# A transformer block with a mixture of experts on one core: routing between the shared steps, one set of LayerNorm statistics, and four smaller reorderings

**Trace summary.** The page is one execution under the profiler, slowest core; times in us unless marked ns, Lnnn a source line. Parts: engine busy times, 40 slices in busy tenths (PEclk is TensorE's granted clock), DMA queues, the critical chain, the costliest instruction groups (busy, mean ns, idle before and its releaser), DMA issues.

```text
span 1032.5 us, 19755 instructions
## 1 busy us (share of the span) xinstructions
PE 931.4 (90%) x6654; PEld 738.0 (71%) x6655; DVE 611.4 (59%) x1444; ACT 319.2 (31%) x634; POOL 369.3 (36%) x481
## 2 busy tenths in 40 slices
PE   3799998999999899999989976999999999999996
PEld 2478767777876777787677765999996655555554
DVE  5466677777677667767766536525443544554454
ACT  3143234233323423342342333435442111111110
POOL 2042332333233233323323230652003665556653
PEclk9699999999999999999999977999999999999999
DMA  6121231221213122131312114799212222222221
GB/s 173 22 42 31 83 73 31 56 59 35 67 41 71 30 54 57 33 69 41 71 21 56 49 51 163 151 199 240 65 41 87 83 90 86 83 81 81 86 82 36
DMA packets 67708, 76.72 MB, mean 74 GB/s; under 512 B 9873, under 2 KB 53586, under 8 KB 67666
## 3 DMA queue, kind: packets, MB, share of 16 engines
q1 hardware_dynamic: 59682, 55.64, 22.4%
q0 software_dynamic: 7984, 20.53, 6.9%
HBM read 45.79 MB, written 21.96 MB: 66 GB/s over the span
## 4 chain that ended last, share of the span: by engine, by line
PE 58%; DVE 14%; POOL 11%; issue 10%; ACT 4%; DMA 2%; DVEq 0%; POOLq 0%; SPq 0%; ACTq 0%
PE bank L1179 12%; PE bank L1180 11%; PE bank L1181 11%; PE bank L1203 6%; PE bank L1223 4%; PE bank L1226 4%; PE bank L1244 3%; PE bank L1486 3%; POOL x2b L485 3%; DMA x3t<-scratch_xt 2%; PE bank L1503 2%; DVE st L813 1%; POOL sx L490 1%; ACT y2t_x L574 1%; POOL hh L490 1%
## 5 line engine op out<-in xcount | busy, mean ns | idle before, releaser
L1486 PE MATMUL bank<-ew,qt 128*128 x312 | 140.6, 593 | 0.8 <-ACT qt L673 0.6
L813 DVE TENSOR_TENSOR st<-bank,cs 128x512 f32<-128x512 f32 x128 | 83.3, 683 | 37.9 <-PE bank L1203 37.9
L1179 PE MATMUL bank<-y2t_hi,w_hi 128*128 128x256 f32 x256 | 77.5, 303 | 22.0 <-DVE y2t_lo L854 22.0
L1486 PEld LDWEIGHTS bank<-ew,qt 128*128 128x128 f32 x312 | 56.3, 190 | 57.2 <-issue 57.2
L440 POOL TENSOR_TENSOR ht_lo<-ht_x,ht_hi 128x512 fp32r<-128x512 f32 x64 | 81.6, 1306 | 0.7 <-ACT ht_hi L598 0.7
L1179 PE MATMUL bank<-sx_hi,sgu_hi 128*128 128x256 f32 x256 | 75.1, 293 | 7.0 <-DVE sx_lo L972 4.9
L1503 PEld LDWEIGHTS bank<-ew,st 128*128 128x128 f32 x312 | 59.2, 190 | 25.9 <-issue 19.9
L1179 PE MATMUL bank<-w_hi,ht_hi 128*128 128x256 f32 x256 | 77.6, 303 | 0.0
L1503 PE MATMUL bank<-ew,st 128*128 x312 | 73.8, 379 | 1.5 <-DVE st L1112 1.5
L1180 PE MATMUL bank<-sx_hi,sgu_lo 128*128 128x256 f32 x256 | 74.6, 292 | 0.0
L1181 PE MATMUL bank<-sx_lo,sgu_hi 128*128 128x256 f32 x256 | 74.6, 291 | 0.0
(11 more groups left out here) (210 smaller groups left out, 2449.2 us busy)
## 6 DMA issues: line engine op xcount, KB each, us to landing
qx<-q_hl SPq DMA_DIRECT2D x128, 64.0 KB, 2.4
xin<-in_L_attn_inputs SPq DMA_DIRECT2D x16, 256.0 KB, 2.7
xr<-in_L_attn_inputs SPq DMA_DIRECT2D x16, 256.0 KB, 3.1
scratch_hy<-hh SPq DMA_DIRECT2D x16, 256.0 KB, 2.2
scratch_xn<-xm SPq DMA_DIRECT2D x16, 256.0 KB, 2.6
scratch_xt<-x3t SPq DMA_DIRECT2D x16, 256.0 KB, 3.0
x3t<-scratch_xt SPq DMA_DIRECT2D x16, 256.0 KB, 4.9
ew<-in_L_ffn_rt_gate SPq DMA_DIRECT2D x8, 512.0 KB
```

Source lines behind the costliest of these rows:

```text
L813: nc.vector.tensor_tensor(st[j % 4][:, :, :], (S0, S1)[j % 2][:, :].rearrange("p (h n) -> p h n", h=G), causal.rearrange("p (a n) -> p a n ...
L1179: mm(dst, a[0], b[0], start=start, stop=False)
L1486: ins = mm(bank[2 * par + a][:, :], xst[par][:, c, :], w[:, c, :], start=(c == 0), stop=(c == KC - 1))
```

**Old kernel.**

- measured time, median of 3: 1030.05 us
- profiled execution's own time: 1034.5 us
- its span: 1032.5 us
- busy PE, DVE, ACT, POOL: 931.4, 611.4, 319.2, 369.3 us

**Reference program.**

```python
x = x + LN(attn(LN(x)))     # outer LayerNorms: eps 1e-5, no scale
x = x + LN(ffn(LN(x)))

def attn(x0):               # inner LayerNorms: eps 1e-6, with scale and bias
    x = LN1(x0);  q, k, v = x @ wq, x @ wk, x @ wv          # 16 heads of 16
    # causal linear attention: phi(a) = relu(a) + 0.001
    o = phi(q) . cumsum(phi(k) v^T) / (phi(q) . cumsum(phi(k)))
    x = o @ wo + x0
    return x + gelu(LN2(x) @ w1 + b1) @ w2 + b2             # MLP 1024

def ffn(x):
    logits = x @ gate_w                                     # 8 experts
    top_id, score = argmax(logits), sigmoid(max(logits))
    shared = swiglu(x; sh_gate, sh_up, sh_down)             # inner width 512
    routed = swiglu(x * score; weights of expert top_id)    # inner width 512
    return shared + routed
```

**Change tried.**

- The second of two LayerNorms in a row (outer, then inner LN1) takes its statistics from those of the first: `z` is made straight from the input with the factor `rz = (var + EPS_Z) ** -0.5`, and the constant `(1 + EPS_INNER) ** -0.5` is folded into the scale. The five operations of the second statistics on VectorE and GpSimd go, and `z` no longer reads `xn`.
- The router's logits are computed with the tokens as the stationary operand, so that they come out with tokens on partitions; the copy `lt` and its transposition go. In full steps they move behind the second transposition of the attention output.
- TensorE transposes `z2` before the last two blocks of the previous MLP's `w2` product, not after.
- GpSimd makes `ht_l` before the reciprocal root of the last LayerNorm (`rsqrt("h")`), not after.
- Shared step 1's gate product moves ahead of the last logits, from its own buffer `x3_1`; shared step 1's activation goes before the routing chain, shared step 2's into it behind its fifth operation, shared step 3's behind it. Expert e is loaded at shared step e + 2, not e - 1.
- In the routed stage VectorE makes the next tile's activation before, not after, it closes the previous tile.

```diff
 # GpSimd, attention step
-                    rsqrt("x", eps_o, s_["lnx"], 6 * (k + 1) + 4, s_["rs_x"], k + 1)
+                    rsqrt_x(k + 1)
                 if b:
                     rsqrt("y", eps_o, s_["lny"], 14 * (k - 2) + 5, s_["rs_y"], k - 2)
-                if b:
-                    rsqrt("h", eps_o, s_["lny"], 14 * (k - 2) + 12, s_["rs_h"], k - 2)
                 if m:
                     for j in range(4):
...
-                if ahead:
-                    rsqrt("n", eps_i, s_["lnn"], 6 * (k + 1) + 4, s_["rs_n"], k + 1)
+                if b:
+                    rsqrt("h", eps_o, s_["lny"], 14 * (k - 2) + 12, s_["rs_h"], k - 2)
+            def rsqrt_x(k):
+                var = lns["x"][1][:, :, 1].rearrange("p (a u) -> p a u", a=1).to_broadcast([P, 2, 2])
+                pool.wait_ge(s_["lnx"], 8 * k + 4)
+                nc.gpsimd.tensor_tensor(ve_xz[:, :, :], var, eps_x[:, :, :], ALU.add).then_inc(s_["rs_x"], 1)
+                pool.wait_ge(s_["rs_x"], 2 * k + 1)
+                nc.gpsimd.tensor_tensor(rs_xz[:, :, :], ve_xz[:, :, :], half_x[:, :, :], ALU.pow).then_inc(s_["rs_x"], 1)
 # VectorE, attention step
                     state(k, 1)
-                    if b:
-                        turn_logits()
                     if ahead and late(k, 1):
-                        ca = in_norm(ca, k + 1, 1 - par)
+                        in_z(ca, k + 1, 1 - par)
                     norm(k, 0)
                     if ahead and late(k, 1):
-                        in_z(ca, k + 1, 1 - par)
+                        in_norm(ca, k + 1, 1 - par)
                     if b:
                         keep_logits()
                     norm(k, 1)
 # VectorE, drain step 17 and routing
                     if not m:
+                        x3_lo(1, 1, x3_1)
                         sh_act(0, 0)
                         sh_act_lo(0, 0, 3)
+                        split_lo(sd, sd_raw, 6)
                 if b and not f:
-                    turn_logits()
+                    if not m:
+                        x3_lo(2, 0)
                     keep_logits()
...
+            sh_act(1, 1)
+            sh_act_lo(1, 1, 3)
             c = Chain(dve, s_["route"], 0, 0)
...
             assert c.n == 5
+            sh_mid(2, 0)
             dve.wait_ge(s_["route_pe"], 1)
...
-            sh_act(1, 1)
-            x3_lo(2, 0)
-            sh_act_lo(1, 1, 3)
+            sh_mid(3, 1)
 # VectorE, routed tile
                 r_sum(t - 1, i, n)
                 r_att(t, 1 - n % 2)
+                r_act(t + 1, n % 2)
                 r_out(t - 1, i, j, n)
-                r_act(t + 1, n % 2)
 # TensorE
-                if f and b:
-                    w2_part(1, range(TAIL, MLP // P)).then_inc(s_["pe_w2"], 1)
                 if m:
...
                     turn(two(R1), z2).then_inc(s_["pe_y2t"], 1)
+                if f and b:
+                    w2_part(1, range(TAIL, MLP // P)).then_inc(s_["pe_w2"], 1)
...
                 def logits():
                     pe.wait_ge(s_["x3t_done"], k - 1)
-                    for c in range(KC):
-                        ins = mm((R1 if m else Y)[0:E, 0:STEP], gw_s[:, c, :], x3t[par][:, c, :], start=(c == 0), stop=(c == KC - 1))
+                    for u in range(2):
+                        for c in range(KC):
+                            ins = mm(U[:, LG + u * E:LG + (u + 1) * E], x3t[par][:, c, tok(u)], gw_s[:, c, :],
+                                     start=(c == 0), stop=(c == KC - 1), skip_group_check=True)
                     ins.then_inc(s_["pe_log"], 1)
...
                     x3_turn()
+                    if not m:
+                        sh_gate(1, 0, 1)
                     logits()
-                    logits_turn(k)
...
+            pe.wait_ge(s_["w_lo"], 6)
+            sh_out(0, 0)
+            sh_gate(2, 1, 0)
             pe.wait_ge(s_["route"], 5)
             hot = rt[0][:, :, :].rearrange("p t e -> p (t e)")
             mm(bank[6][:, 0:NT * E], strict, hot, start=True, stop=True)
             mm(bank[6][:, NT * E:2 * NT * E], ones, hot, start=True, stop=True).then_inc(s_["route_pe"], 1)
-            sh_gate(1, 0, 1)
-            pe.wait_ge(s_["w_lo"], 6)
-            sh_out(0, 0)
-            sh_gate(2, 1, 0)
             sh_out(1, 1)
 # SyncE, shared step
-                if ahead:
+                if s + 3 < NS:
                     hold(sp, s_["sx_lo"], s + 2)
                     sh_load(s + 3, 1 - par)
-                if expert:
-                    expert_load(s + 1)
+                if s == E:
+                    sp.wait_ge(s_["w_lo"], 6)
+                if 2 <= s < 2 + E:
+                    expert_load(s - 2)
                 sh_store(s, par)
```

More of the change, by code:

```diff
@@ L39 @@
 EPS_OUTER, EPS_INNER, KERNEL_EPS = 1e-5, 1e-6, 1e-3
+EPS_Z = EPS_OUTER * EPS_INNER / (1 + EPS_INNER)
 C_ID, C_CAUSAL, C_STRICT, C_ONES = 0, P, 2 * P, 3 * P
@@ L120, in build @@
         sd_raw = at("sd_raw", [P, I // P, D], 76 * KB)
+        x3_1 = at("x3_1", [P, KC, STEP], 72 * KB)
         x1_h, x1_l, x1_x = pair("x1t", [P, KC, STEP], 120 * KB)
@@ L148, in build @@
         erev = cs[:, C_EREV:C_EREV + E]
-        half = sb("half", [P, 2])
+        half_x = sb("half", [P, 2, 2])
+        half = half_x[:, 0, :]
+        eps_x = sb("eps_x", [P, 2, 2])
         eps_o = sb("eps_o", [P, 2])
@@ L178, in build @@
                for n in ("x", "n", "a", "y", "h")}
+        ve_xz, rs_xz = sb("ve_xz", [P, 2, 2]), sb("rs_xz", [P, 2, 2])
+        rz = rs_xz[:, 1, :]
+        lns["x"] = (lns["x"][0], lns["x"][1], lns["x"][2], rs_xz[:, 0, :])
         logit = sb("logit", [P, NT, E])
-        lt = at("lt", [P, STEP], 128 * KB)[0:E, :]
         top = xr[:, 1, 0:NT]
@@ L213, in build @@
             "c_load w_load xr_ld expanded zeroed sh_w ex_w tnum_ld "
-            "small_c pool_c x2b_done htl_done rs_x rs_n rs_a rs_y rs_h "
+            "small_c pool_c x2b_done htl_done rs_x rs_a rs_y rs_h "
             "w_hi x1x_done x1t_done qh_done y2x_done y2t_done kt_done gelu hth_done x3t_done o_done att_done "
-            "w_lo x1l_done y2l_done kl_done al_done ql_done qt_done kk_done vx_done masks state norm lnx lnn "
-            "lna lny lt_done logit_done "
-            "pe_zt pe_q pe_k pe_v pe_y2t pe_kt pe_w1 pe_x3t pe_log pe_lt pe_u pe_sc pe_av pe_otr pe_att "
+            "w_lo x1l_done y2l_done kl_done al_done ql_done qt_done kk_done vx_done masks state norm lnx ln1s "
+            "lna lny logit_done "
+            "pe_zt pe_q pe_k pe_v pe_y2t pe_kt pe_w1 pe_x3t pe_log pe_u pe_sc pe_av pe_otr pe_att "
             "pe_wo pe_w2 "
@@ L320, in step @@
                 if ahead:
-                    hold(sp, s_["lnx"], 6 * (k + 1))
+                    hold(sp, s_["lnx"], 8 * (k + 1))
                     sp.dma_start(xin[par][:, :, :], pick(xv, k + 2)).then_inc(p_["xin_ld"][par], 16)
@@ L358, in _ @@
             sh_load(0, 0)
+            sp.wait_ge(s_["pe_sc"], 4 * NS)
+            sp.wait_ge(p_["xt_s"][1], 16 * (NS // 2 - 1))
+            sp.dma_start(x3_1[:, :, :].rearrange("p a n -> p (a n)"),
+                         xt_d[1:2].rearrange("a p n -> p (a n)")).then_inc(p_["sld"][1], 16)
+            sp.dma_start(sd_raw[:, :, :], shd.rearrange("(c p) n -> p c n", p=P)).then_inc(s_["sh_w"], 16)
             step(NS + 1, NS // 2, 1, False, False, True, False)
-            sp.wait_ge(s_["pe_sc"], 4 * NS)
-            sp.dma_start(sd_raw[:, :, :], shd.rearrange("(c p) n -> p c n", p=P)).then_inc(s_["sh_w"], 16)
             sp.wait_ge(s_["pe_y2t"], NS)
@@ L373, in _ @@
             sp.wait_ge(p_["xt_s"][1], 16 * (NS // 2))
-            sh_load(1, 1)
             for par in range(2):
@@ L380, in _, with sh_step @@
             sp.wait_ge(s_["pe_w2"], NS)
-            expert_load(0)
-            def sh_step(s, par, expert, ahead=True):
-                if ahead:
+            def sh_step(s, par):
+                if s + 3 < NS:
                     hold(sp, s_["sx_lo"], s + 2)
                     sh_load(s + 3, 1 - par)
-                if expert:
-                    expert_load(s + 1)
+                if s == E:
+                    sp.wait_ge(s_["w_lo"], 6)
+                if 2 <= s < 2 + E:
+                    expert_load(s - 2)
                 sh_store(s, par)
[L391 to L401, removed]
+            for s in range(NS):
+                sh_step(s, s % 2)
             sp.wait_ge(p_["rst"][0], 16 * ((NRT + 1) // 2))
@@ L410, in _ @@
             nc.gpsimd.memset(zrow, 0.0).then_inc(s_["zeroed"], 1)
-            nc.gpsimd.memset(half[:, :], -0.5).then_inc(s_["small_c"], 1)
+            nc.gpsimd.memset(half_x[:, :, :], -0.5).then_inc(s_["small_c"], 1)
             nc.gpsimd.memset(eps_o[:, :], EPS_OUTER).then_inc(s_["small_c"], 1)
             nc.gpsimd.memset(eps_i[:, :], EPS_INNER).then_inc(s_["small_c"], 1)
+            nc.gpsimd.memset(eps_x[:, 0, :], EPS_OUTER).then_inc(s_["small_c"], 1)
+            nc.gpsimd.memset(eps_x[:, 1, :], EPS_Z).then_inc(s_["small_c"], 1)
```

(63 more changed lines are left out.)

**After the run.** The kernel now needs 2.5% more time.

The kernel after takes 1058.12 us (median of 4 runs, 1057.23 to 1060.39) against 1032.53 us before (1027.92 to 1035.95). The ratio is 1.0254, with a 95% interval of 1.0204 to 1.0304: 2.5% slower. The profiled execution has a span of 1056.5 us, against 1032.5 before. All these runs and those of the experiments are fast ones except one (1095.22 us, in the second experiment), which the ratio there leaves out.

What follows compares the result with a forecast made beforehand. The prediction took TensorE to bound the attention and shared stages, and a GpSimd loop the routed tile. Gains of 25 + 12 + 4 = 41 us gave 989, put at 995 because next waits meet some of each gain; range 980 to 1012.

Steps and rivals of the forecast that it cites:

- the earlier split: GpSimd in the attention step: making the split earlier is neutral, as its results are used later anyway.
- strongest way to slower: Routed loops stay locked, about 1 us for each of 37 tiles, and attention keeps no gain: 1055 us; slower 0.02.
- z2's transposition ahead of six w2 matmuls: Attention step: the matmuls fill about 0.7 us of TensorE's 1.6 us wait for y2t_lo.
- The wait of 0.5 us for av: Attention step: should vanish, as the VectorE stretch before it loses its second statistics and the lt copy.
- Logits with the tokens stationary: Attention step: cost 0.44 us like four transpositions, against 0.84 plus 0.21 for logits and transposition, so 0.6 goes.
- The handover: Attention to shared stage: shared step 2's gate product starts near 642 instead of 653.10, a gain of 11 us.
- The drain's own gain of 1: End of the attention stage: the drain logits give 1 us more, beside the handover's 11.
- Later expert loads: Shared stage, stretch from 680 to 720: loads spread later should cost 4 us less.
- Swapping the two VectorE operations of the routed tile: Routed stage: swapping r_act and r_out leaves the 6.28 us GpSimd loop alone to set the tile; 0, perhaps 1 lost.
- The prediction's feared case: Routed stage: r_out behind r_act waits for ScalarE, two loops stay locked, each of 37 tiles pays about 1 us.

Runs made afterwards that it cites:

- the second experiment: The kernel before with only rsqrt("h") moved behind GpSimd's four splits of the MLP state: 1087.81 us, ratio 1.0581.

**Why the prediction was wrong.**

The prediction said 995 us, range 980 to 1012, with a chance of 0.93 for faster. The kernel took 1058.12 us, 2.5% slower than before.

**Main cause.** Moving GpSimd's four splits of the MLP state ahead of a reciprocal root made them overlap two VectorE operations that stand in front of the attention masks. The normalisation of x went from 0.41 to 1.37 us (twice a step) and the sum hh from 0.68 to 1.79, 3 us a step. The masks came late, TensorE waited up to 2.7 us for them, and in nine of the 13 steps with such a wait the granted clock then fell to 0.5 for 3 to 10 us. With that one order put back the kernel took 1006.24 us; with that order alone moved in the kernel before it took 1087.81; with the splits held back until the sum was written it took 1007.89. Beside the kernel before (1029.83 us in the same session) the rest of the change is therefore a gain of about 24 us, and the moved split a loss of about 52.

**The step that failed.** The prediction called the earlier split neutral because its results are used later anyway. It looked at who reads the result and not at who works beside it. The trace of before held the warning: xm, which ran beside the splits from 577.88 on, took 1.70 us for the two halves, while x's normalisation, the same operation on the same shape, took 0.74 at 571.00.

```profile
571.00 0.74 DVE L718 TENSOR_SCALAR x<-x,mv_y,rs_y 128x256 f32<-128x256 f32 x2 [1.08 <-POOL rs_y L427]
...
578.99 1.70 DVE L718 TENSOR_SCALAR xm<-hh,mv_h,rs_h 128x256 f32<-128x256 f32 x2
```

```profile
577.88 3.94 POOL L440 TENSOR_TENSOR ht_lo<-ht_x,ht_hi 128x512 fp32r<-128x512 f32 x3
```

The Trainium skill states the rule behind it: "SBUF — State Buffer", section "SBUF: two separate sides", says that VectorE and GpSimd share one pair of SBUF ports as an exclusive lock, taken for a whole instruction; on VectorE's side by operations in a two-port mode and, against a GpSimd operation that reads SBUF, as the splits do, by those with two SBUF inputs. This case agrees in who is hit: the tensor_scalar on SBUF (0.41 to 1.37 us) and the sum of two SBUF tensors (0.68 to 1.79) are, the masks with a PSUM input (0.68) are not. A split lasts 1.30 us, and the two operations take 0.96 and 1.11 longer, as if each waited for a split in hand. That it is this lock, and that the tensor_scalar runs in a two-port mode, is the account of the Trainium skill; the runs show only that the overlap does it.

**The step was not only longer but slower.** A step of the kernel with the order put back is 34.72 us. In the kernel after it is 37.0 where the clock holds, so the late masks cost 2.3 us directly, and 38.15 on average, so the clock costs another 1.1. In one hit step the stretch from the second score product to the first transposition of the attention output took 14.43 us (519.31 to 533.74), against 10.50 with the order put back (515.70 to 526.20). That idling comes before a lower clock fits the Trainium skill, "TensorE: Matmul & The Clock Gate", section "What's actually happening", by which the throttled state is the default and activity releases it. With the order put back the clock stays at 1.00 from 150 to 550. The prediction had no term for the clock in the attention stage, as it stood at 1.00 there.

**A number that came close by luck.** The prediction's strongest way to slower ended at 1055 us. It had the routed stage's two loops lock at about 1 us a tile and the attention stage merely lose its gain. In fact the routed stage grew by 1.2 us in all, and the attention steps took 31.7 us more than before.

**The other terms**, read in the kernel with the order put back where nothing else is said:

- z2's transposition ahead of six w2 matmuls was to fill 0.7 us of TensorE's wait for y2t_lo, the low part of the transposed z2. The wait went from 1.6 to 0.9: right.
- The wait of 0.5 us for av, the attention output, was to vanish with the second statistics and the lt copy. It is gone: right.
- Logits with the tokens stationary were to cost 0.44 us, as four transpositions do. They take 0.81, in the kernel after (536.10 to 536.91) as with the order put back (528.56 to 529.37): four products leave eight records, where four transpositions leave four. Against the 1.05 us of logits and transposition before, 0.24 is gained, not 0.6. The term was mis-sized.
- Together these were to bring 1.8 us a step; 36.03 - 34.72 = 1.31 came, as mask waits also grew from 6.6 to 10.4 us in 400. The first `wo` sum comes 4.6 us earlier (53.0 to 48.4), which the prediction had left out.
- The handover was to bring 11 us. In the kernel after, shared step 2's gate product starts 19.3 us after step 0's (652.23 to 671.56), before 29.7 (623.42 to 653.10): 10.3 us, close. The drain's own gain of 1 was lost in the kernel after, where TensorE waits 4.63 us for xm: there GpSimd holds the reciprocal root back behind splits that wait for ScalarE. With the order put back that wait is 0.99, and from the last `wo` sum to shared step 0 it takes 28.8 us instead of 29.9.
- Later expert loads were to save 4 us. No saving shows: from that gate product to the routed stage it took 137.9 us in the kernel after instead of 133.6. Two matmuls of the routing stand in it now, and the wait for a block behind the expert loads has moved and grown: TensorE idles 3.43 us at 735 to 739, and 5.2 us in three such waits, instead of 2.16 in one at 696 to 699. No run puts the loads alone back, so their own share stays open.
- Swapping the two VectorE operations of the routed tile was to cost 0 to 1 us. The GpSimd loop has kept its length, 6.28 us from one scatter to the next (904.41 to 910.69), and the stage is 1.2 us longer in the kernel after, 2.4 with the order put back. The prediction's feared case, two loops locked at 1 us more a tile, did not come.

Without the moved split the change gave 1006.24 us and not 995. The profiled execution is then 27.8 us shorter than before (1032.5 to 1004.7), where the terms had summed to 41. Up to the last `wo` sum 24.3 us came of 25, as the logits and mask waits took back about what the earlier start gave; at the handover and in the drain 11.1 came of 12; behind it 5.2 us were lost where 4 were to be won; and the routed stage lost 2.4. So the term of the expert loads is most of this second miss.

In the profile of the kernel after, the wait that gives the expert loads away, and the routed loop:

```profile
737.05 0.63 ACT L539 ACTIVATE sx_hi<-x3t 128x512 fp32r<-128x512 f32 x1 [7.80 <-DMA x3t<-scratch_xt]
...
738.79 0.42 PE L1183 MATMUL bank<-sx_hi,sgu_hi 128*128 128x256 f32 x1 [3.43 <-DVE act_x L990]
```

```profile
904.41 1.06 POOL L512 DMA_INDIRECT out<-xm,vx  x1 [1.73 <-DVE xm L1150]
...
910.69 1.05 POOL L512 DMA_INDIRECT out<-xm,vx  x1 [1.83 <-DVE xm L1150]
```

**What to carry to other kernels.**

When work moves on GpSimd, look at what VectorE does in the new place and in the old one: here a tensor_scalar and a sum of two tensors, all in SBUF, took 0.96 and 1.11 us longer beside GpSimd splits of 1.30 us, and only the place decides whether that lands on slack or ahead of TensorE. The sign is already in the old trace, as the same operation with two durations; here 0.74 us in one place and 1.70 in another. If a GpSimd operation is not urgent, let it wait for the VectorE operations that are: one wait on a semaphore gave back 50 us.

**What the runs showed that was not expected.**

- A wait of little more than 2 us in TensorE's stream can be followed by a clock of 0.5 for 3 to 10 us, although the stream was busy before and after; in other steps a wait of the same 2.2 us (213.93) is followed by none.
- The same moved order cost 58 us in the kernel before and 52 in the kernel after.
- A float32 matmul with a moving side of only 8 columns is not cheap: four such products take 0.81 us, against 0.84 for two with 256 columns.
